# A decoder layer on one core: seams between groups overlapped, and inverses evicted by two engines

### Which function is being tuned?

```python
def step(state, inp):                       # scan over the 128 tokens, for each sequence and head
    q_t, k_t, v_t, g_t, b_t = inp
    state = state * jnp.exp(g_t)[..., None, None]
    delta = b_t[..., None] * (v_t - jnp.einsum('bhk,bhkv->bhv', k_t, state))
    state = state + jnp.einsum('bhk,bhv->bhkv', k_t, delta)
    return state, jnp.einsum('bhk,bhkv->bhv', q_t, state)
...
x = x + attn(layernorm(x), W_qkv, W_z, W_b, W_a, ...)   # conv, silu, the scan, rms norm, gate, W_out
...
score = jnp.einsum('bshd,bsgd->bshg', Q, K)             # second part: 16 x 16 scores for each token
attn = jnp.einsum('bshg,bsgd->bshd', softmax(score), V)
...
x = x + bitlinear(new_gelu(bitlinear(layernorm(x), w1)), w2)
```

### What does the change do?

- x of the next group is loaded into a free part of `gam` and normalised, transposed (`turn`) and multiplied into gates (`gate_rows`) between the last steps of the current group; the gate products read an F32 copy of the transposed x, 8 matmuls for 16. The fourth group is emitted on its own, behind a loop over three.
- The fourth group issues the loads of the last phase's weights and first sequences ahead of its last store.
- Of the eight evictions of the inverses ScalarE makes the even ones, VectorE the odd ones, over five PSUM banks; the first N and M products wait for the substitution alone.
- In the last phase the scores lie in PSUM, one buffer for two; the attention sums move to the upper half of the bank of the V projection, whose matmuls wait until they are read.

```diff
+        spare = gam[:, 0:8].rearrange("p h b t -> p (h b t)")
+        xin = spare[:, 0:GB * D].rearrange("p (b d) -> p b d", b=GB)
...
+        INV_BANKS = (3, 4, 5, 6, 7)
+        PER_LATE = NSB * LATE + EVAC // 2
...
         # SyncE
-                sp.dma_start(xg[:, :, :], x[bass.ds(g * GB, GB)]...).then_inc(ld_x, 16)
+                load_x(xg, g, ld_xg)
...
+                    if u == NU - 4 and not final:
+                        load_x(xin, g + 1, ld_x)
+                if final:
+                    phase_d_sync_early(nc, sp, DV, x1_dram, ctx_in, Wq, Wk, Wv, Wo, bq, bk, bv, bo, w1, w2)
                 sp.wait_ge(group_open, g + 2)
...
         # GpSimd
-                pool.wait_ge(b_inv, EVAC * (g + 1))
+                pool.wait_ge(b_v, 2 * (SB - 1) * (g + 1))
                 m_next(0, 0)
...
                 low_parts(n0 + NU - 3, 1)
+                if not final:
+                    ln_root(g + 1)
...
         # ScalarE
+            def turned(g):
+                act.wait_ge(xn_tr, g + 1)
                 for k in range(DK):
-                    nc.scalar.copy(xh[:, k, :], bank(k)).then_inc(xh_ready, 1)
+                    nc.scalar.copy(xT[:, k, :], bank(TURN[k]))
+                    nc.scalar.copy(xh[:, k, :], bank(TURN[k])).then_inc(xh_ready, 1)
...
-                for r in range(EVAC):
+                for r in range(0, EVAC, 2):
                     act.wait_ge(b_itr, g * EVAC + r + 1)
                     nc.scalar.copy(diag[:, :, 4 * r:4 * r + 4].rearrange("p q c -> p c q"),
-                                   bank(SOLVE_BANKS[r % 3], 4, P)).then_inc(b_inv, 1)
+                                   bank(INV_BANKS[r % 5], 4, P)).then_inc(b_inv, 1)
...
+                if not final:
+                    turned(g + 1)
                 round_out(n0 + NU - 2, 0, NU // 2 - 1)
                 squares(n0 + NU - 1)
                 round_out(n0 + NU - 1, 1, NU // 2 - 1)
+                if not final:
+                    gate_logs(g + 1)
...
         # VectorE
-                dve.wait_ge(b_inv, EVAC * (g + 1))
-                n_next(0, 0)
+                dve.wait_ge(b_v, 2 * (SB - 1) * (g + 1))
+                n_part(0, 0)
+                for i in range(2):
+                    dve.wait_ge(st_zs[i], 16 * (NU // 4) * (g + 1) + 16)
+                for r in range(1, EVAC, 2):
+                    dve.wait_ge(b_itr, g * EVAC + r + 1)
+                    nc.vector.tensor_copy(diag[:, :, 4 * r:4 * r + 4].rearrange("p q c -> p c q"),
+                                          bank(INV_BANKS[r % 5], 4, P)).then_inc(b_late, 1)
+                dve.wait_ge(b_inv, EVAC // 2 * (g + 1))
+                dve.wait_ge(b_late, PER_LATE * (g + 1))
+                inverse_part(0, 0)
...
-                unit(n0 + NU - 1, KH - 1, 1, 0, 0, NU // 2 - 2, later=False, later2=False)
+                # (each ln_*/gate_* below only if not final)
+                ln_stats(g + 1, range(0, 2))
+                w_open(KH - 1, n0 + NU - 1, 1)
+                onorm(n0 + NU - 3)
+                w_last(n0 + NU - 2, 0)
+                w_first(n0 + NU - 1, 1)
+                gated(n0 + NU - 3, 1, NU // 2 - 2)
+                ln_stats(g + 1, range(2, GB))
+                ln_means(g + 1)
+                w_half(n0 + NU - 1, 1)
+                ln_apply(g + 1)
                 onorm(n0 + NU - 2)
                 w_last(n0 + NU - 1, 1)
                 gated(n0 + NU - 2, 0, NU // 2 - 1)
+                ln_low(g + 1)
                 onorm(n0 + NU - 1)
                 gated(n0 + NU - 1, 1, NU // 2 - 1)
+                gate_sum(g + 1)
                 ...
                 nc.vector.tensor_copy(xg_flat, banks(0, 2)).then_inc(c_back, 1)
+                gate_decay(g + 1)
+                gate_beta(g + 1)
                 dve.wait_ge(c_back, 3 * g + 3)
-                nc.vector.tensor_copy(xg_flat, banks(4, 2)).then_inc(group_open, 1)
+                nc.vector.tensor_copy(xg_flat, banks(6, 2)).then_inc(group_open, 1)
...
         # TensorE
-                        for part in (xh, xl):
-                            ins = nc.tensor.matmul(..., part[:, k, b * P:(b + 1) * P].bitcast(F32), wab[:, k, :], ...)
+                        ins = nc.tensor.matmul(ABP[:, b, :], xT[:, k, b * P:(b + 1) * P], wab[:, k, :],
+                                               start=(k == 0), stop=(k == DK - 1))
...
                 unit(last, 1, later2=False)
+                if not final:
+                    turn(g + 1)
                 step_a(last + 1, 0, this=False)
                 gtrans(last - 1)
                 outputs(last, 1)
                 wout(last - 2)
                 wout(last - 1)
+                if not final:
+                    gate_rows(g + 1)
...
         # the last phase
-    T.sc = c.take(2, XH, XH)
+    T.sc = ps[:, 3, 0:D].rearrange("p (h g) -> p h g", h=XH)
...
-            v.tensor_tensor(T.sc[:, i], T.sc[:, i], T.rden[:, i].unsqueeze(2).to_broadcast([P, XH, XH]),
+            v.tensor_tensor(T.sc, T.sc, T.rden[:, i].unsqueeze(2).to_broadcast([P, XH, XH]),
                             ALU.mult).then_inc(T.s_den, 1)
...
+            pe.wait_ge(T.s_v, t + 2 if live(T, s, 1, whole) else T.NB)
...
-                    ins = nc.tensor.matmul(ps[:, 3, k * P:(k + 1) * P],
+                    ins = nc.tensor.matmul(ps[:, 2, D + k * P:D + (k + 1) * P],
...
+                if m == 2:
+                    if live(T, s, -1, whole):
+                        pe.wait_ge(T.s_aT, t)
```

More of the change, by code:

```diff
@@ L120, in decoder_layer @@
         convb_raw, o = view(o, P)
[L121 to L129, removed]
+        spare = gam[:, 0:8].rearrange("p h b t -> p (h b t)")
+        xin = spare[:, 0:GB * D].rearrange("p (b d) -> p b d", b=GB)
+        xn = spare[:, GB * D:2 * GB * D].rearrange("p (b d) -> p b d", b=GB)
+        xT = spare[:, 2 * GB * D:3 * GB * D].rearrange("p (k n) -> p k n", k=DK)
+        ab_e, ab_y, ab_a, ab_l = [spare[:, 3 * GB * D + i * GB * HV:3 * GB * D + (i + 1) * GB * HV]
+                                  .rearrange("p (b n) -> p b n", b=GB) for i in range(4)]
+        gm = [view(0, 8, P)[0], view(3200, 8, P)[0]]
         qk_acc, o = view(0, 2, 2, TOK)
@@ L171, in bank @@
             return v
+        TURN = (2, 4)
+        ABP = bank(5)[:, 0:GB * 2 * HV].rearrange("p (b n) -> p b n", b=GB)
         def banks(i, n, *dims):
@@ L183, in decoder_layer @@
         ld_x = sem("ld_x")
+        ld_xg = sem("ld_xg")
         ld_wqk = [sem(f"ld_wqk{i}") for i in range(2)]
@@ L296, in _, with load_x, group @@
                 sp.dma_start(dst, src).then_inc(ld_small, 16)
+            def load_x(dst, g, landed):
+                sp.dma_start(dst[:, :, :], x[bass.ds(g * GB, GB)].rearrange("b p d -> p b d")).then_inc(landed, 16)
+            load_x(xin, 0, ld_x)
             qk_src = W_qkv.rearrange("(k p) n -> p k n", p=P)
             z_src = W_z.rearrange("(k p) n -> p k n", p=P)
-            with sp.Fori(0, NG) as g:
+            def group(g, final):
                 sp.wait_ge(group_open, g + 1)
@@ L363, in _ @@
                     load_gate(u % 2, u // 2)
+                    if u == NU - 4 and not final:
+                        load_x(xin, g + 1, ld_x)
+                if final:
+                    phase_d_sync_early(nc, sp, DV, x1_dram, ctx_in, Wq, Wk, Wv, Wo, bq, bk, bv, bo, w1, w2)
                 sp.wait_ge(group_open, g + 2)
                 sp.dma_start(x1_dram[bass.ds(g * GB, GB)].rearrange("b p d -> p b d"), x1s[:, :, :]).then_inc(st_x1, 16)
+            with sp.Fori(0, NG - 1) as g:
+                group(g, False)
+            group(NG - 1, True)
             sp.wait_ge(st_x1, 16 * (NG + 1))
-            phase_d_sync(nc, sp, DV, x1_dram, ctx_in, Wq, Wk, Wv, Wo, bq, bk, bv, bo, w1, w2, out)
+            phase_d_sync(nc, sp, DV, x1_dram, ctx_in)
         def substitute(eng, g):
@@ L403, in _, with ln_root @@
                                pattern=[[-1, P]], channel_multiplier=1).then_inc(masks, 1)
-            with pool.Fori(0, NG) as g:
+            def ln_root(g):
                 pool.wait_ge(ln_mv, GB * (g + 1))
@@ L504, in _ @@
                 low_parts(n0 + NU - 1, 1)
+            ln_root(0)
+            with pool.Fori(0, NG - 1) as g:
+                group(g, False)
+            group(NG - 1, True)
             phase_d_pool(nc, pool, DV, mhalf)
@@ L516, in _, with gate_logs @@
             nc.scalar.activation(ghalf[:, :], gamma[:, :], ACT.Copy, scale=0.5).then_inc(expA, 1)
-            with act.Fori(0, NG) as g:
+            def turned(g):
                 act.wait_ge(xn_tr, g + 1)
+                apart(act)
                 for k in range(DK):
-                    nc.scalar.copy(xh[:, k, :], bank(k)).then_inc(xh_ready, 1)
+                    nc.scalar.copy(xT[:, k, :], bank(TURN[k]))
+                    nc.scalar.copy(xh[:, k, :], bank(TURN[k])).then_inc(xh_ready, 1)
+            def gate_logs(g):
                 act.wait_ge(ab_mm, g + 1)
```

(117 more changed lines are left out.)

40 lines of the change are left out of this document (25 added, 15 removed).

### What did one profiled run look like?

The page is one execution under the profiler, slowest core; times in us unless marked ns, Lnnn a source line. Parts: engine busy times, 40 slices in busy tenths (PEclk is TensorE's granted clock), DMA queues, the critical chain, the costliest instruction groups (busy, mean ns, idle before and its releaser), DMA issues.

```text
span 2640.2 us, 54501 instructions
## 1 busy us (share of the span) xinstructions
PE 2281.2 (86%) x16140; PEld 1708.4 (65%) x16157; DVE 1994.1 (76%) x2915; ACT 1396.1 (53%) x2917; POOL 1156.2 (44%) x1220
## 2 busy tenths in 40 slices
PE   6988999958988999959898999679889999478886
PEld 3864777745855777637746777448547777366774
DVE  4987787826986788638886878359878877499996
ACT  3747555515746555426475555247465555136565
POOL 0440556521621555404504565306306555388871
PEclk9989999969989999869899999789899999689997
DMA  0105121110132212101051212101241111300000
GB/s 24 44 29 184 43 63 60 58 43 23 39 111 98 64 56 64 49 25 40 22 189 44 64 57 62 49 16 40 79 137 51 61 62 52 101 21 23 26 15 15
DMA packets 168164, 151.87 MB, mean 58 GB/s; under 512 B 13584, under 2 KB 143184, under 8 KB 168080
## 3 DMA queue, kind: packets, MB, share of 16 engines
q1 hardware_dynamic: 165776, 148.69, 18.1%
q10 hardware_dynamic: 2304, 2.10, 0.2%
HBM read 112.98 MB, written 37.75 MB: 57 GB/s over the span
## 4 chain that ended last, share of the span: by engine, by line
PE 77%; DVE 8%; issue 5%; POOL 4%; ACT 3%; DMA 2%; SPq 1%; DVEq 0%; ACTq 0%; POOLq 0%
PE ps L983 13%; PE ps L1059 8%; PE ps L1071 8%; PE ps L1128 8%; PE ps L1115 6%; PE ps L1107 5%; PE ps L1085 5%; PE ps L999 5%; PE ps L975 4%; PE ps L1007 4%; PE ps L1121 3%; PE ps L1792 2%; PE ps L1080 2%; PE ps L964 1%; POOL qkm L1415 1%
## 5 line engine op out<-in xcount | busy, mean ns | idle before, releaser
L429 POOL TENSOR_TENSOR diag<-gam,kkm x224 | 163.1, 728 | 371.7 <-DVE kkm L766 323.6
L853 DVE SCALAR_TENSOR_TENSOR arena<-ps,convwb,arena 128x508 f32<-128x508 f32 (+2 forms) x384 | 284.1, 740 | 36.9 <-DVE arena L853 17.1
L482 POOL TENSOR_TENSOR gl<-arena,gh 128x512 fp32r<-128x512 f32 x128 | 163.3, 1276 | 268.9 <-ACT gh L654 268.9
L756 DVE SCALAR_TENSOR_TENSOR arena<-ps,convwb,arena 128x508 f32<-128x508 f32 (+2 forms) x384 | 255.7, 735 | 11.0 <-issue 9.2
L983 PE MATMUL ps<-xh,wh 128*128 128x512 f32 x512 | 222.1, 434 | 42.3 <-DVE arena L853 24.0
L654 ACT CAST gh<-arena 128x512 fp32r<-128x512 f32 x128 | 79.2, 619 | 328.1 <-DVE arena L889 328.1
L416 POOL TENSOR_TENSOR wl<-w_raw,wh 128x256 fp32r<-128x256 f32 x128 | 95.1, 743 | 309.5 <-ACT wh L543 309.5
L1071 PE MATMUL ps<-arena 32*32 32x224 f32 (+3 forms) x4096 | 218.8, 313 | 0.0
L983 PE MATMUL ps<-xl,wh 128*128 128x512 f32 x512 | 204.1, 399 | 0.0
L983 PE MATMUL ps<-xh,wl 128*128 128x512 f32 x512 | 202.1, 395 | 0.0
L877 DVE TENSOR_TENSOR arena<-arena,ps 32x512 f32<-32x512 f32 x128 | 88.9, 694 | 149.4 <-PE ps L1085 149.3
(11 more groups left out here) (238 smaller groups left out, 5827.5 us busy)
## 6 DMA issues: line engine op xcount, KB each, us to landing
w_raw<-in_L_attn_W_qkv SPq DMA_DIRECT2D x256, 128.0 KB, 2.4
zs_scratch<-diag SPq DMA_DIRECT2D x64, 512.0 KB, 2.9
arena<-zs_scratch SPq DMA_DIRECT2D x128, 256.0 KB, 2.8
wo<-in_L_attn_W_out SPq DMA_DIRECT2D x128, 128.0 KB, 2.1
diag<-in_L_attn_W_z SPq DMA_DIRECT2D x64, 128.0 KB, 2.6
w_raw<-in_L_attn_W_z SPq DMA_DIRECT2D x32, 128.0 KB, 2.4
zw<-in_L_attn_W_z SPq DMA_DIRECT2D x32, 128.0 KB, 2.3
arena<-in_x SPq DMA_DIRECT2D x4, 512.0 KB, 3.7
```

Source lines behind the costliest of these rows:

```text
L756: nc.vector.scalar_tensor_tensor(acc, bank(2 * i + part, GB, P)[:, :, 0:P - tap], convwb[:, tap, bass.ds(kh + part * KH, 1)], acc, ALU.mul ...
L853: nc.vector.scalar_tensor_tensor(acc, bank(2, GB, P)[:, :, 0:P - tap], convwb[:, tap, bass.ds(2 * kh + h + 2 * KH, 1)], acc, ALU.mult, ALU ...
```

### How fast was the old version?

| | |
|---|---|
| time, median of 3 runs | 2647.0 us (2646.78 to 2656.1) |
| the profiled execution: own time, span | 2641.91 us, 2640.2 us |
| mean granted TensorE clock | 0.926 of full speed |
| busy share TensorE, VectorE, ScalarE, GpSimd | 86%, 76%, 53%, 44% |
| chain that ended last, by engine | TensorE 77%, VectorE 8%, issue 5%, GpSimd 4%, ScalarE 3%, DMA 2% |
| HBM traffic | 112.98 MB read, 37.75 MB written |

### What happened to the run time?

New time over old: 0.9577, so faster.

| | before | after |
|---|---|---|
| time, median of 4 runs each | 2649.2 us (2646.78 to 2656.1) | 2536.78 us (2528.9 to 2550.1) |
| ratio to before | | 0.9577, 95% interval 0.9532 to 0.9622 |
| the profiled execution: own time, span | 2641.91 us, 2640.2 us | 2537.26 us, 2535.4 us |
| mean granted TensorE clock | 0.926 | 0.943 |
| busy share TensorE, VectorE, ScalarE, GpSimd | 86%, 76%, 53%, 44% | 89%, 78%, 55%, 43% |

The kernel became 112 us faster. The next fence is the chain of waits of the kernel after (start us, length us, engine, tile, line): first the inverses of group one, then the first seam, then the entry to the last phase. It answers to the earlier trace rows.

What follows compares the result with a forecast made beforehand. The prediction took the chain of waits, mostly with TensorE last (77%), as the bound, and VectorE in the last phase. Gains of 65, 14, 14 and 13 us sum to 106 us: about 2540 us, 8 times in 10 between 2505 and 2582.

Steps and rivals of the forecast that it cites:

- Seam: Between groups: the 32.8 us serial chain moves into the old group's tail, net 22 us a seam, 65 us in three.
- the longer tail: Tail of the old group: inserted transposes, gate rows and their vector and scalar steps lengthen it by an estimated 8 us.
- Hand-over to the last phase: Entry to the feed-forward weights: loads issued early leave perhaps 8 us of bias and statistics work, 14 us less.
- Inverses: Four evictions on each engine in parallel and first N product off the path: 3.5 us in each of four groups, 14 us.
- Last phase: Scores in PSUM shorten VectorE's normalisation by about 1 us; less TensorE's waits, 0.8 us for each of 16 tiles, 13 us.
- TensorE's new waits: Last phase: waits on the evicted attention, charged against the normalisation's gain of about 1 us, leaving 0.8 us a tile.
- The way to a slower kernel: Tails stretched by a seam's full 30 us, PSUM scores and TensorE's waits costing 48 us: about 2667 us; chance of slower 0.03.

### Why was the prediction right, and where its terms were not?

The prediction said 2540 us and the measured median is 2537 us. The main cause is the one it named first: the serial seam between groups, 31.5 to 32.1 us from the last eviction to the next decay product, shrank to 1.2 to 3.9 us. With the seams alone changed the kernel was 73 us faster (ratio 0.9721, interval 0.9698 to 0.9745); with the seams alone put back it was 57 us slower than the changed kernel by the ratios (0.9797 against 0.9581). But the sum came out partly because its errors cancelled: three of four forecast gains were larger than their terms, and a loss had none.

- Seam, forecast 65 us: some 3 us left of each gap, and a tail 8 us longer in the group before it. The residue of 3 us was right (3.9, 3.4, 1.2). The step that was mis-sized is the longer tail, called 8 us: it grew by 2.9, 3.0 and 3.6 us against before. At an equal clock, 0.83 and 0.84, the kernel with its seams put back shows 29.8 us and the changed one 34.1: 4.3 us. Most of the inserted work fell into gaps, for between these two kernels the tail holds 5.2 us more work on VectorE, 7.0 on ScalarE and 3.1 on TensorE. Seam and tail gave 77 us in the profile.
- Hand-over to the last phase, forecast 14 us because VectorE no longer waits for late loads. It measured 13.8 in the profile, and 13.4 us came back in the trace when the loads were put back, though the total of that kernel doesn't show it (ratio 0.9580 against 0.9577). The 8 us left for bias and statistics work were 8.7.
- Inverses, forecast 3.5 us a group, 14 in all: 2.8 from four evictions on each of two engines, 0.7 from the first product taken off the path. The stretch from the last gate row to the first system product shrank by 5.5, 4.3, 4.9 and 4.5 us, 19 in all. In group one the halved eviction gave about 3.4 us of it. VectorE's first product, now ahead of the last eviction, and the copy of the inverse, now much shorter (0.23 us for 1.28), gave 1.2 where the forecast counted 0.7. The last 0.8 us had no term: TensorE's six projection matmuls ahead of the first system product took 2.12 us in place of 2.93, while the granted clock over this pause was 0.94 in place of 0.81.
- Last phase, forecast 0.8 us a sequence. It was 1.48 us a step, 24 us in all. The forecast charged TensorE's new waits against the gain (by the runs at most 0.2 us) and saw only the normalisation (1.48 to 0.43 us); the subtraction fell too (0.96 to 0.43 us), and these two sum to 1.58 us. VectorE paced the steps (busy for 257 of 271 us in 15 steps before, 230 of 248 after), so this is nearly the whole step's gain. The reason was missed as well: the forecast took the 1.48 us for the operation's own pace, 0.3 us at the pace of a PSUM eviction, but in 15 of its 16 steps the operation stood waiting for GpSimd's product and ended 0.28 us behind it. With the scores alone put back in SBUF the step was 18.26 us and the kernel took 2564 us.
- Start of the kernel, no term: 2.4 us. The gate rows take half the matmuls, and 3.65 us in place of 7.1 there.
- The clock, no term, and this is the step that failed: the sum took all other stages as unchanged. In the profiled execution, the stretches from decay products to gate rows lost 16.8 us and the pipelines 18.1 us, at granted clocks of 0.92 to 0.97 where before had 0.96 to 1.00, with the same number of matmuls.

Where this loss belongs is partly shown. All twelve pipelines with the old inverses (before, the inverses put back, the seam alone) took 270.6 to 271.2 us; the twenty with the new ones took 271.2 to 278.6. Behind the shorter pause the clock is often lower, and part of its gain goes there: putting the inverses back cost 9 us by the ratios and 13.5 us by the medians, not 19. Among the twenty the length goes with the granted clock of the pause before: ten pauses at 0.91 to 0.92 are followed by pipelines of 271.2 to 271.5 us, the ten others (0.82 to 0.83, or 0.93 to 0.95) by 273.1 to 278.6 us. The stretches behind a closed seam averaged 217.6 us, behind a serial one 213.1, so closing three seams gave back some 13 of 77 us. Which group is hit changes from one execution of the same code to the next. Why the clock falls where it does stays open, and so does the difference between 73 us for the seam added alone and 57 us for the seam taken away; clock shares that vary between executions make it hard to settle.

The way to a slower kernel that the prediction named, tails longer by a whole seam and scores in PSUM at a cost of 3 us a sequence, did not occur: the tail grew by about 3 us, and the scores gained.

### What carries over to other kernels?

A serial chain between two rounds of a loop is best moved into the idle gaps of the round before: about 30 us of chain cost 3 to 4 us of longer tail. An operation can be slow for want of access rather than for its work, so compare it with one of equal size elsewhere, move one operand, and see whether the other engine's stalls end too. When the sum of a forecast fits, check its terms all the same: stages left out of it lost 35 us here, with the same matmuls at a lower granted clock.

### What did the runs show of the hardware?

**VectorE and GpSimd hold each other up over SBUF.** While VectorE's product of 4096 elements (4.42 us) had its operands in SBUF, GpSimd's power of one element took 4.72 us; with the scores in PSUM the product still took 4.42 us and the power 0.57. VectorE's operations of 256 elements fell from 1.48 and 0.96 to 0.43 us; before, 29 of 32 ended 0.28 to 0.29 us after the product of GpSimd beside them. With the scores alone put back in SBUF all this returned (4.72, 1.49 and 0.91 us). The Trainium skill, "SBUF — State Buffer", section "SBUF: two separate sides", states that the two engines share a pair of SBUF ports as an exclusive lock, held for a whole instruction, and that a VectorE operation with two SBUF inputs takes it against a GpSimd operation that reads SBUF. The traces agree: in both directions the later operation ended just behind the earlier one (0.42 to 0.43 us for the power, 0.28 to 0.29 us on VectorE), and one operand in PSUM ended it.

**The time of the same code followed the granted clock over 23 us.** Eight runs of one kernel went from 2526.81 us (mean clock 0.949) to 2550.1 us (0.938). The clock also fell, for 31 us, at the end of a stretch of dense work. Two neighbouring stretches of the kernel after, the later one first:

```profile
703.00:734.00 31.00, 22.39 (x87) 20.45 (x88) 19.36 (x31) 4.32 (x5) 12.09 (x10) 0.50 0.00 0
690.00:702.00 12.00, 12.00 (x69) 10.53 (x69) 11.04 (x20) 7.66 (x9) 7.64 (x10) 1.00 0.11 33
```

TensorE was busy for all of the 12 us at full clock (2.4 GHz). At 702.7 us it began a pause of 1.30 us; at 703.3 the clock fell to half (1.2 GHz), and it stood there for 31 us with 22.4 us of work. In all 32 passes of this stage (four groups in eight profiles) the long stretch at full clock ended 0.5 to 2.7 us after TensorE had begun a pause of 1.2 to 1.3 us. The length of the pause doesn't decide it alone: four pauses of 1.41 to 1.58 us between 578 and 615 us, in the same stretch at full clock, brought no fall. The Trainium skill, "TensorE: Matmul & The Clock Gate", section "What's actually happening", calls the low clock the default, which activity releases. The seam of before agrees: 0.50 from 568.4 to 599.9 us, where TensorE worked for 9.1 of 31.5 us. Why the half clock lasted 31 us here, and 10.2 us at the same place in group three of the same profile, stays open.

**A loop's turn costs when nothing hides it.** In the first seam after, 3.08 us of the chain (from 567.19) are VectorE between the loop's last instruction and its next pass, 1.06 of them beside the eviction. In the six profiles with closed seams the first two seams take 3.4 to 3.9 us; the third, where the last group's code follows straight on, takes 1.2 us. What the engine does in the 3.08 us isn't shown.
